# Transformer block on 8 cores: scores on alternating row halves, up-stage loads on one queue, last up units and first down blocks by token halves

## Chip, cores and metric

One Trainium2 chip, 8 cores, each on its own 1024 tokens, with no exchange between them. The metric is the device time in microseconds (us) of the slowest core.

## The reference, cut to what matters

```python
h = rmsnorm(x, attn_norm_w)                  # x: layernorm of the input
qkv = bitlinear(h, qkv_w)                    # q, k rotated by rope
scores = einsum('bnhqd,bnhkd->bnhqk', qb, kb) * scale      # causal, in 8 blocks of 256 tokens
ctx = softmax(scores) @ v
x1 = x + bitlinear(ctx, o_w)
gate, val = split(rmsnorm(x1, ffn_norm_w) @ ffn_up_w.T)
y = x1 + bitlinear(silu(gate) * val, ffn_down_w)           # then x + y, and a second, ternary FFN
# bitlinear(x, w): x by token and w as a whole are rounded to integers,
# x to 127 / max|x|, w to -1, 0, 1 by 1 / mean|w|; the product is scaled back
```

## The kernel before

Each core runs one program, written by hand for five engines and tied by semaphores; there is no scheduler. An array `arena` holds all of SBUF, `pall` all of PSUM as eight banks of 512 fp32 columns; tiles are views at fixed offsets, so a new owner of a place waits for the old one.

*Prologue* (0 to about 193 us). The 48 units of 1 MB of the qkv weight are read once to sum their absolute values. Most sums run on ScalarE (L872), those whose numbers stand in the list `MD` on VectorE (`mean_sum`, L1091), unit 47 by halves on both. VectorE also normalises the 8 row tiles; TensorE transposes them (L472), VectorE copies them to `actT` (`ln_copies`, L1102). VectorE builds a diagonal of token scales (`diag`, L1085, semaphore `sh_dg`), which two fp32 matmuls with ones (L489, semaphore `sh_bc`) spread over the partitions for the rope tables. The closing sum `csum` of all unit sums gives the scale, and with it the weights are rounded: one pass times the scale plus a constant on VectorE (`first_pass`) or ScalarE (L893), one Sign on ScalarE (L914, L962).

*QKV, attention, o* (to about 748 us). The work is cut into slots `s`, one output tile of 16 matmuls of 512 columns each. In 32 slots TensorE first runs a score block (`scores`, L507 to L513): for each of two heads `h`, that lie in partitions 0 to 63 and 64 to 127 in two parts `j`, the products of 256 and of 128 columns, and the mask added by a matmul with the identity. A head has its own bank. Row maxima, exponentials, transposes and the product with v follow in the next slots. SyncE loads weights into six staging buffers `fst` in a fixed order.

*Up* (to 1218.5 us). 64 units of 128 output rows, gate and value by turns, each over two token halves `th` (`up_half`, L673); a half is 16 matmuls. GpSimd's queue loads the units with a cast to bf16 into four buffers `upr` (L422), a buffer being free when unit n-4 is done. In the same queue stand, from unit 9 on, at each second unit, a row tile of x (L428) and a store of its sum with the attention result (`x2_store`, L409), each behind a wait for VectorE's addition `x2_add`. SyncE's queue loads the 32 down units of 1 MB a first time (L394), and ScalarE sums them (`dn_mean`, L987), spread by a formula over its 64 Silus (L994). VectorE multiplies gate and value into `sv_t(m)` (semaphore `up_sv`) and keeps the running maximum `maxacc` (`up_max`). At unit 58 TensorE waits for the down sum `csum_d` (L668).

*Turn to down.* After the last up half TensorE transposes the maxima (L691), VectorE makes the scales of all 1024 tokens, TensorE spreads them (L696), VectorE copies them to `cbc` (L1405). Then VectorE rounds the 32 blocks `sv_t(k)`: a multiplication (L1085) and an add and subtract of the constant 1.5 x 2^23 (L1082, semaphore `dn_rnd`). SyncE loads the down units again (L403), ScalarE rounds them (L1001, and the Sign at L1007, semaphore `dn_q`), and TensorE takes the units n in order (L710): a unit is four blocks k times eight token tiles `tc`, 32 matmuls. The first eight units make the first quarter of the output.

```python
for w in range(3):
    for qd in range(8):
        n = 8 * w + qd
        e.wait_ge(S("dn_q"), n + 1)
        for tc in range(NTC):
            if w == 0 and tc == 0:
                e.wait_ge(S("dn_rnd"), 4 * qd + 4)
```

The second FFN follows (L780, L821) to the end.

## Time and profile before

| | |
|---|---|
| runs of before | 2938.03, 2935.18, 3408.62 us; median 2938.03 |
| the profiled execution | 2934.11 us; span of its slowest core (core 2) 2932.5 us |
| spans of all cores | 2912.8 to 2932.5 us |
| granted TensorE clock of the cores | 0.989 to 0.993 |
| TensorE busy in the span | 2690.8 us (92%) |
| VectorE, ScalarE busy | 1886.8 us (64%), 1499.3 us (51%) |

All rows below are of core 2. One run of the three stands far above the other two; the two agree within 0.1%. Busy shares are means over stages with different limits, so the stages are read apart. Times in rows count from the span's start.

### The profile page before, as it was taken

To read this page: it belongs to the slowest core of one execution; us is meant where nothing else is said; L and a number is where in the kernel's file an instruction comes from. 1 tells how busy PE (TensorE), PEld (TensorE's weight loads), DVE (VectorE), ACT (ScalarE), POOL (GpSimd) and SP (SyncE) were. 2 spreads that over 40 slices of the span, in tenths; PEclk is the share of its full clock that TensorE was granted. 3 is DMA by queue.
4 is the path that set the end of the run, shared out by engine and by line. 5 is a ranking of instruction groups with operands and counts; after the bars stand their busy time and mean duration, and the time that the engine had idled before them with its cause. 6 is when DMAs were issued, how large, how long until landed. Compare 5 with 4: busy or idle time off the path is not lost.

```text
span 2932.5 us, 45496 instructions; the slowest of 8 cores (2912.8 to 2932.5 us)
## 1 busy us (share of the span) xinstructions
PE 2690.8 (92%) x16366; PEld 1418.8 (48%) x16366; DVE 1886.8 (64%) x2765; ACT 1499.3 (51%) x1418; POOL 117.8 (4%) x192
## 2 busy tenths in 40 slices
PE   1159999999998999799999999999999999999999
PEld 0024444454443444344444444444444446888887
DVE  4659776675333222471568888888888886777776
ACT  4674675543222222366346666666666665445543
POOL 0000000000011000010000000000000000010000
PEclk9999999999999999899999999999999999999999
DMA  9987755223499777375434444444444444454452
GB/s 295 344 283 244 255 177 168 87 73 87 109 245 244 178 175 179 99 257 182 172 131 144 144 144 143 139 139 142 143 144 141 141 139 156 173 192 170 171 173 102
DMA packets 87486, 500.31 MB, mean 171 GB/s; under 512 B 9905, under 2 KB 18225, under 8 KB 36961
## 3 DMA queue, kind: packets, MB, share of 16 engines
q1 hardware_dynamic: 61170, 387.15, 39.1%
q0 software_dynamic: 22640, 85.08, 12.0%
...
q14 instruction: 84, 0.69, 0.1%
...
## 4 chain that ended last, share of the span: by engine, by line
PE 82%; DMA 9%; DVE 4%; issue 3%; ACT 1%; DVEq 0%; SPq 0%; ACTq 0%; POOL 0%; POOLq 0%
PE pall L780 31%; PE pall L821 15%; PE pall L673 12%; PE pall L632 6%; DMA arena<-wqkv_u 4%; PE pall L710 4%; PE pall L601 3%; PE pall L649 3%; PE pall L733 2%; DMA arena<-x 2%; DMA arena<-wdn_u 2%; PE pall L753 2%; DVE arena L1085 1%; DVE arena L1082 1%; PE pall L472 1%
## 5 line engine op out<-in xcount | busy, mean ns | idle before, releaser
L1085 DVE TENSOR_TENSOR arena<-arena 128x2048 bf16<-128x2048 bf16 (+3 forms) x744 | 846.9, 1145 | 113.3 <-DVE arena L1085 35.7
L780 PE MATMUL pall<-arena 128*128 128x512 bf16 x4096 | 915.4, 380 | 3.6 <-DVE arena L1085 2.6
L780 PEld LDWEIGHTS pall<-arena 128*128 128x128 bf16 x4096 | 385.2, 98 | 468.3 <-issue 31.4
L1021 ACT ACTIVATE arena<-arena 128x2048 bf16<-128x2048 f32 x192 | 364.7, 1899 | 200.4 <-DVE arena L1085 200.4
L821 PE MATMUL pall<-arena 128*128 128x256 bf16 x4096 | 466.4, 273 | 0.0
L673 PE MATMUL pall<-arena 128*128 128x512 bf16 x2048 | 449.0, 382 | 17.0 <-DMA arena<-wup_u 16.4
L821 PEld LDWEIGHTS pall<-arena 128*128 128x128 bf16 x4096 | 396.5, 98 | 58.1 <-issue 12.4
L1085 DVE TENSOR_TENSOR arena<-arena,pall 128x512 f32<-128x512 f32 (+1 forms) x322 | 209.1, 683 | 293.1 <-PE pall L673 273.5
L1026 ACT ACTIVATE arena<-arena 128x2048 bf16<-128x2048 f32 x192 | 365.5, 1904 | 35.3 <-PE pall L821 34.6
L673 PEld LDWEIGHTS pall<-arena 128*128 128x128 bf16 x2048 | 201.2, 98 | 263.4 <-issue 27.1
L1039 ACT ACTIVATE pall<-arena 128x512 f32<-128x512 bf16 x128 | 77.0, 601 | 343.7 <-DVE arena L1085 337.3
L632 PE MATMUL pall<-arena 128*128 128x512 bf16 x1024 | 231.8, 381 | 0.0
L472 PE MATMUL pall<-arena 128*128 128x128 bf16 x576 | 51.2, 241 | 164.2 <-DVE arena L1081 160.7
L1081 DVE TENSOR_SCALAR arena<-pall 128x128 bf16<-128x128 f32 (+1 forms) x193 | 64.5, 334 | 201.5 <-PE pall L743 201.5
L710 PE MATMUL pall<-arena 128*128 128x512 bf16 x768 | 168.5, 382 | 12.2 <-DVE arena L1082 12.2
L994 ACT ACTIVATE arena<-pall 128x512 f32<-128x512 f32 x64 | 37.9, 595 | 240.4 <-PE pall L673 240.3
L1088 DVE SCALAR_TENSOR_TENSOR arena<-arena 128x128 bf16<-128x128 f32 (+4 forms) x272 | 143.6, 537 | 26.6 <-ACT arena L956 4.9
L1091 DVE TENSOR_REDUCE arena<-pall 128x32 f32<-128x256 f32 (+4 forms) x258 | 114.3, 454 | 66.7 <-PE pall L513 63.1
L632 PEld LDWEIGHTS pall<-arena 128*128 128x128 fp8e4 x1024 | 98.5, 98 | 109.8 <-issue 2.2
L472 PEld LDWEIGHTS pall<-arena 128*128 128x128 bf16 x576 | 43.3, 109 | 183.8 <-issue 172.4
L914 ACT ACTIVATE arena<-arena 128x2048 fp8e4<-128x2048 f32 x63 | 124.6, 2000 | 14.4 <-DVE arena L1082 12.7
L710 PEld LDWEIGHTS pall<-arena 128*128 128x128 bf16 x768 | 75.2, 98 | 106.5 <-issue 18.3
...
## 6 DMA issues: line engine op xcount, KB each, us to landing
arena<-wgu_u SPq DMA_DIRECT2D x128, 1024.0 KB, 5.2
arena<-wqkv_u SPq DMA_DIRECT2D x64, 1024.0 KB, 9.1
arena<-wdn_u SPq DMA_DIRECT2D x64, 1024.0 KB, 6.2
arena<-wpr_u SPq DMA_DIRECT2D x64, 1024.0 KB, 5.0
arena<-wo_u SPq DMA_DIRECT2D x32, 1024.0 KB, 7.6
arena<-wup_u POOLq DMA_DIRECT2D x64, 512.0 KB, 6.9
arena<-wqkv_u ACTq DMA_DIRECT2D x24, 1024.0 KB, 13.1
arena<-x SPq DMA_DIRECT2D x16, 1024.0 KB, 9.4
```

The costliest lines, as they stand in the source:

```text
L472: i = e.transpose(dst[:, j * 128:(j + 1) * 128], src[:, j * 128:(j + 1) * 128], identb)
L632: mm = e.matmul(pm[s % 4][:], kc(tern[n % 8])[:, k, :], actT[:, k, th * 4:th * 4 + 4, :].rearrange("p t c -> p (t c)"), start=k == 0, stop ...
L673: mm = e.matmul(pm[up_bank(u, th)][:], kc(upr[u % 4])[:, k, :], actT[:, k, th * 4:th * 4 + 4, :].rearrange("p t c -> p (t c)"), start=k == ...
L710: mm = e.matmul(pm[tc][:], svq_t(k)[:, tc * 128:(tc + 1) * 128], dnq[qd][:, kk * 512:(kk + 1) * 512], start=k == 0, stop=k == DN_K - 1)
L780: mm = e.matmul(pm[o % 5][:], kc(wqg[u % 3])[:, k, :], svq_t(k)[:, th * 512:(th + 1) * 512], start=k == 0, stop=k == KD - 1)
L821: mm = e.matmul(pm[tc // 2][:, (tc % 2) * 256:(tc % 2 + 1) * 256], h2_t(8 * ch + kk)[:, tc * 128:(tc + 1) * 128], kcu(u, wqg[u % 3])[:, kk ...
L914: e.activation(out=oq[n] if kind == "or" else tern[n % 8], in_=src, func=AF.Sign, bias=cNMAG, saturate=False).then_inc(S("rnd"), 1)
L1021: e.activation(out=wab[u % 2], in_=stg[n % 2], func=AF.Abs).then_inc(S("tw_abs"), 1)
L1026: e.activation(out=wqg[u % 3], in_=stg[u % 2], func=AF.Sign).then_inc(S("tw_sgn"), 1)
L1085: return e.tensor_tensor(out=out, in0=a, in1=b, op=op)
L1088: return e.scalar_tensor_tensor(out=out, in0=a, scalar=sc, in1=b, op0=op0, op1=op1)
L1091: return e.tensor_reduce(out=out, in_=in_, axis=AX.X, op=op, apply_absolute_value=absval)
```

## The change

Four edits.

1. *Prologue.* Unit 46 leaves `MD`, so ScalarE sums it. The diagonal, the copies of the last row tile and the two fp32 matmuls leave the path to the closing sum: the copies stand behind VectorE's pass of unit 1, the diagonal behind that of unit 3, the matmuls at the start of slot 2. Staging buffer 4 lies where the diagonal lies, and its first load now waits for them.
2. *Scores.* The masks come first, by one matmul per head over both places; then the products, the two heads by turns.
3. *Up-stage loads.* x tiles and x2 stores move from GpSimd's to SyncE's queue and are spread from VectorE step 2 to 14 (`XA`, before 3 to 10); the first 12 down sums come every 2.5 Silus and the other 20 every 1.2 (`DM_AT`, before all every 1.7).
4. *Turn.* Units 60 to 63 run token half 0 first, then half 1; the scale of each half is made on its own, that of half 0 while half 1 of the last three units runs. The first 12 blocks are rounded and multiplied by halves (down units 0, 1, 2 for half 0, then for half 1). Of the blocks 13, 16, 19, 22, 25, 28, VectorE does only the multiplication; ScalarE adds and subtracts the constant behind its Signs of down units 5 to 8. `rounds(j0, j1)` is the old rounding loop over half blocks.

```diff
     def up_o(u, th):
 
-        if u < 4:
-            return 4 * th + u
+        if u < 4 or u >= 60:
+            return 2 * (u - u % 4) + 4 * th + u % 4
...
+    def one_half(m):
+        return m < 2 or m >= 30
...
+    DN_H = 12
...
+    DN_A = list(range(DN_H + 1, 29, 3))
+    dtmp_a = PV(192, 128, T, F32)
...
+    XA = [2 + 7 * t // 4 for t in range(NTC)]
+    DM_AT = [3 + 5 * n // 2 if n < 12 else 33 + 6 * (n - 12) // 5 for n in range(NDN)]
+    UP_LOADS = [(DM_AT[n - 1] + 0.5 if n else -1, "d", n) for n in range(NDN)]
+    UP_LOADS += [(2 * XA[t - 1] + 2.7 if t else -0.5, "x", t) for t in range(NTC)]
+    UP_LOADS += [(2 * XA[t] + 2.6, "s", t) for t in range(NTC)]
+    UP_LOADS = [(kind, i) for _, kind, i in sorted(UP_LOADS)]
...
-    MD = [5 * t + (3 if t % 2 else 4) for t in range(NTC)] + [44, 46]
+    MD = [5 * t + (3 if t % 2 else 4) for t in range(NTC)] + [44]
...
+            elif q == 4:
+                e.wait_ge(S("sh_bc"), 2)
...
-        for n in range(NDN):
-            if n:
-                e.wait_ge(S("dn_abs"), n)
-            e.dma_start(out=stg[0], in_=wdn_u[n]).then_inc(S("dm_ld"), 16)
+        for kind, i in UP_LOADS:
+            if kind == "d":
+                if i:
+                    e.wait_ge(S("dn_abs"), i)
+                e.dma_start(out=stg[0], in_=wdn_u[i]).then_inc(S("dm_ld"), 16)
+            elif kind == "s":
+                e.wait_ge(S("x2_add"), i + 1)
+                x2_store(e, i)
+            else:
+                if i:
+                    e.wait_ge(S("x2_add"), i)
+                e.dma_start(out=stg[1], in_=x_in[i * 128:(i + 1) * 128, :]).then_inc(S("xa_ld"), 16)
...
-            if n >= 9 and n % 2:
-                t = (n - 9) // 2
-                if 0 < t <= NTC:
-                    e.wait_ge(S("x2_add"), t)
-                if t < NTC:
-                    e.dma_start(out=stg[1], in_=x_in[t * 128:(t + 1) * 128, :]).then_inc(S("xa_ld"), 16)
-                if 0 < t <= NTC:
-                    x2_store(e, t - 1)
...
-        e.wait_ge(S("sh_dg"), 1)
-        for h in range(2):
-            e.matmul(pm[6 + h][:], ones128, diag[:, h * 512:(h + 1) * 512], start=True, stop=True).then_inc(S("sh_bc"), 1)
...
+            k0 = 256 * b
             for h in range(2):
-                hs = slice(64 * h, 64 * h + 64)
-                k0 = 256 * b
-                for j in range(2):
+                e.matmul(pall[:, 2048 + 512 * h:2560 + 512 * h].rearrange("p (i c) -> p i c", i=4)[:, 0:3:2, :], identb,
+                         maskb.unsqueeze(1).broadcast_to([128, 2, 128]), start=True, stop=False, skip_group_check=True)
+            for j in range(2):
+                for h in range(2):
+                    hs = slice(64 * h, 64 * h + 64)
                     e.matmul(pm[4 + h][:, 128:384], q[j][hs, k0 + 128:k0 + 256], q[2 + j][hs, k0:k0 + 256],
-                             start=j == 0, stop=False, skip_group_check=True)
-                e.matmul(pm[4 + h][:, 256:384], identb, maskb, start=False, stop=False, skip_group_check=True)
-                for j in range(2):
-                    e.matmul(pm[4 + h][:, 0:128], q[j][hs, k0:k0 + 128], q[2 + j][hs, k0:k0 + 128],
                              start=False, stop=False, skip_group_check=True)
-                mm = e.matmul(pm[4 + h][:, 0:128], identb, maskb, start=False, stop=True, skip_group_check=True)
+            for j in range(2):
+                for h in range(2):
+                    hs = slice(64 * h, 64 * h + 64)
+                    mm = e.matmul(pm[4 + h][:, 0:128], q[j][hs, k0:k0 + 128], q[2 + j][hs, k0:k0 + 128],
+                                  start=False, stop=j == 1, skip_group_check=True)
             mm.then_inc(S("at_s"), 1)
 
         def turn_p(n):
...
+            if s == 2:
+                e.wait_ge(S("sh_dg"), 1)
+                for h in range(2):
+                    e.matmul(pm[6 + h][:], ones128, diag[:, h * 512:(h + 1) * 512], start=True, stop=True).then_inc(
+                        S("sh_bc"), 1)
...
+                if k == 4 and middle is not None:
+                    middle(0)
...
+        def max_turn(h):
+            e.wait_ge(S("up_max"), 62 + 2 * h)
+            for j in range(4):
+                mm = e.transpose(pm[4 * h][:, j * 128:(j + 1) * 128], maxacc[:, (h * 4 + j) * 128:(h * 4 + j + 1) * 128],
+                                 identf)
+            mm.then_inc(S("mx_tr"), 1)
+
+        def max_cast(h):
+            e.wait_ge(S("mx_dg"), h + 1)
+            e.matmul(pm[4 * h + 1][:], ones128, dgm[h], start=True, stop=True).then_inc(S("mx_bc"), 1)
+
+        for u in range(4, 60):
             up_half(u, 0)
             up_half(u, 1)
-
...
-        e.wait_ge(S("up_sv"), 64)
-        e.wait_ge(S("up_max"), 64)
-        for b in range(2):
-            for j in range(4):
-                mm = e.transpose(pm[b][:, j * 128:(j + 1) * 128], maxacc[:, (b * 4 + j) * 128:(b * 4 + j + 1) * 128],
-                                 identf)
-            mm.then_inc(S("mx_tr"), 1)
-        e.wait_ge(S("mx_dg"), 1)
-        for b in range(2):
-            e.matmul(pm[2 + b][:], ones128, dtmp[0][:, b * 512:(b + 1) * 512], start=True, stop=True).then_inc(
-                S("mx_bc"), 1)
-
...
+        def down_tile(n, tc):
+            for kk in range(4):
+                k = 4 * (n % 8) + kk
+                mm = e.matmul(pm[tc][:], svq_t(k)[:, tc * 128:(tc + 1) * 128],
+                              dnq[n % 8][:, kk * 512:(kk + 1) * 512], start=k == 0, stop=k == DN_K - 1)
+            mm.then_inc(S("dn_t"), 1)
+
+        for th in range(2):
...
+                e.wait_ge(S("dn_rnd"), rounded(4 * n + 3, th))
+                for tc in range(4 * th, 4 * th + 4):
+                    down_tile(n, tc)
+                if th == 0 and n == 0:
+                    max_turn(1)
+                if th == 0 and n == 1:
+                    max_cast(1)
+        for n in range(DN_H // 4, 24):
+            e.wait_ge(S("dn_q"), n + 1)
+            if n < 8:
+                round_wait(e, 4 * n, 4 * n + 4, 1)
...
-            if ndm < min(NDN, (i - 2) * NDN // 54):
+            if ndm < NDN and DM_AT[ndm] <= i:
...
-                e.wait_ge(S("dn_t"), 8 * (n - 7))
+                e.wait_ge(S("dn_t"), down_done(n - 8, 7))
             e.activation(out=dnq[n % 8], in_=stg[n % 2], func=AF.Sign, bias=cNMAG).then_inc(S("dn_q"), 1)
+            for a in {5: (0,), 6: (1,), 7: (2, 3), 8: (4, 5)}.get(n, ()):
+                e.wait_ge(S("dn_ta"), a + 1)
+                A(e.activation(out=dtmp_a, in_=dtmp_a, func=AF.Identity, bias=cMAG))
+                A.wait()
+                e.activation(out=svq_t(DN_A[a]), in_=dtmp_a, func=AF.Identity, bias=cNMAG).then_inc(S("dn_ra"), 1)
...
-        e.wait_ge(S("const_ld"), 80)
-        tt(diag.rearrange("p (t f) -> p t f", t=8), identf.unsqueeze(1).broadcast_to([128, 8, 128]),
-           inv_sh.unsqueeze(2).broadcast_to([128, 8, 128]), ALU.mult).then_inc(S("sh_dg"), 1)
-        ln_copies(NTC - 1)
-        mean_sum(46)
...
+        first_pass("u", 1, "qkv")
+        ln_copies(NTC - 1)
+        for n in range(2, 4):
             first_pass("u", n, "qkv")
+        e.wait_ge(S("const_ld"), 80)
+        tt(diag.rearrange("p (t f) -> p t f", t=8), identf.unsqueeze(1).broadcast_to([128, 8, 128]),
+           inv_sh.unsqueeze(2).broadcast_to([128, 8, 128]), ALU.mult).then_inc(S("sh_dg"), 1)
         C(ts(a_q, inv_sh, isw["qkv"]))
...
+        def scale_made(h):
+            e.wait_ge(S("mx_tr"), h + 1)
+            c = slice(4 * h, 4 * h + 4)
+            C(red(mxt[:, c], pm[4 * h].rearrange("p (t f) -> p t f", t=4), ALU.max))
...
+            tt(dgm[h].rearrange("p (t f) -> p t f", t=4), identf.unsqueeze(1).broadcast_to([128, 4, 128]),
+               c8[:, c].unsqueeze(2).broadcast_to([128, 4, 128]), ALU.mult).then_inc(S("mx_dg"), 1)
+
+        def scale_cast(h):
+            e.wait_ge(S("mx_bc"), h + 1)
+            C(e.tensor_copy(cbc[:, 512 * h:512 * h + 512], pm[4 * h + 1][:]))
+            C.wait()
+
...
+        def last_gate(i):
+            m, th = SV_ORDER[i]
+            cs = slice(th * 512, (th + 1) * 512)
+            e.wait_ge(S("up_silu"), i + 1)
+            e.wait_ge(S("up_mm"), up_o(2 * m + 1, th) + 1)
+            tt(sv_t(m)[:, cs], sg[i % 2], pm[up_bank(2 * m + 1, th)][:], ALU.mult).then_inc(S("up_sv"), 1)
...
+        scale_made(0)
+        last_gate(62)
+        scale_cast(0)
+        rounds(0, 6)
+        last_gate(63)
+        rounds(6, 8)
+        scale_made(1)
+        rounds(8, DN_H)
+        scale_cast(1)
+        rounds(DN_H, 2 * DN_H)
+        c, made = 2 * DN_H, None
+        for k in range(DN_H, DN_K):
+            if k in DN_A:
+                a = DN_A.index(k)
+                if a:
+                    e.wait_ge(S("dn_ra"), a)
+                tt(dtmp_a, sv_t(k), cbc, ALU.mult).then_inc(S("dn_ta"), 1)
```

TensorE, the first score block and what follows it. Before:

```order
L632 MATMUL pall<-arena 128x512 x128
L507 MATMUL pall<-arena 128x256 x2
L509 MATMUL pall<-arena 128x128
L511 MATMUL pall<-arena 128x128 x2
L513 MATMUL pall<-arena 128x128
L507 MATMUL pall<-arena 128x256 x2
L509 MATMUL pall<-arena 128x128
L511 MATMUL pall<-arena 128x128 x2
L513 MATMUL pall<-arena 128x128
L632 MATMUL pall<-arena 128x512 x24
```

and now, with the two fp32 matmuls (L616) some slots ahead of it:

```order
L655 MATMUL pall<-arena 128x512 x32
L616 MATMUL pall<-arena 128x512 x2
L655 MATMUL pall<-arena 128x512 x96
L686 MATMUL pall<-arena 128x512 x128
L549 MATMUL pall<-arena 128x2x128 x2
L554 MATMUL pall<-arena 128x256 x4
L559 MATMUL pall<-arena 128x128 x4
L686 MATMUL pall<-arena 128x512 x24
```

Twelve matmuls in two runs by head have become ten in three runs by kind, and the fp32 matmuls stand inside the stream.

TensorE from the last up units (L673, now L729) to the down units (L710, now L764). Before:

```order
L673 MATMUL pall<-arena 128x512 x192
L691 MATMUL pall<-arena 128x128 x8
L696 MATMUL pall<-arena 128x512 x2
L710 MATMUL pall<-arena 128x512 x768
```

and now:

```order
L742 MATMUL pall<-arena 128x128 x4
L729 MATMUL pall<-arena 128x512 x20
L748 MATMUL pall<-arena 128x512
L729 MATMUL pall<-arena 128x512 x28
L764 MATMUL pall<-arena 128x512 x16
L742 MATMUL pall<-arena 128x128 x4
L764 MATMUL pall<-arena 128x512 x16
L748 MATMUL pall<-arena 128x512
L764 MATMUL pall<-arena 128x512 x736
```

The transposes and the spreading matmul have become two of each, one pair inside the up units, one inside the first down units.

GpSimd's queue in the up stage, before:

```order
L422 DMA arena<-wup_u 128x2048 x10
L428 DMA arena<-x 128x2048
L422 DMA arena<-wup_u 128x2048 x2
L428 DMA arena<-x 128x2048
L409 DMA x_hbm<-arena 1024x1x256
L422 DMA arena<-wup_u 128x2048 x2
```

and SyncE's queue now (GpSimd's is `wup_u` 64 times):

```order
L442 DMA arena<-wdn_u 128x2048
L449 DMA arena<-x 128x2048
L442 DMA arena<-wdn_u 128x2048 x2
L464 DMA x_hbm<-arena 1024x1x256
L449 DMA arena<-x 128x2048
L442 DMA arena<-wdn_u 128x2048
```

## Rows read from the trace of the kernel before

**Rows 1.** The page, the chain that ended last, by engine.

```profile
PE 82%; DMA 9%; DVE 4%; issue 3%; ACT 1%; DVEq 0%; SPq 0%; ACTq 0%; POOL 0%; POOLq 0%
```

**Rows 2.** Windows: length, busy PE, PEld, DVE, ACT, POOL, granted clock, DMA share, GB/s.

```profile
185.00:190.00 5.00, 3.75 (x4) 1.17 (x4) 4.82 (x6) 0.00 (x0) 0.00 (x0) 1.00 1.02 355
260.00:300.00 40.00, 38.93 (x233) 18.41 (x234) 38.47 (x54) 18.87 (x40) 0.00 (x0) 1.00 0.60 208
340.00:380.00 40.00, 40.00 (x221) 18.80 (x220) 29.35 (x46) 24.77 (x35) 0.00 (x0) 1.00 0.71 245
934.00:938.00 4.00, 4.00 (x14) 1.50 (x13) 0.00 (x0) 2.00 (x2) 0.00 (x0) 0.67 1.02 291
1000.00:1100.00 100.00, 100.00 (x465) 45.34 (x464) 27.18 (x43) 23.60 (x30) 7.41 (x14) 1.00 0.70 171
```

**Rows 3.** Timeline of the prologue's end: start, duration, instruction, [idle before it].

```profile
182.93 1.06 ACT L872 ACTIVATE arena<-arena 128x1024 bf16<-128x1024 f32 x1 [0.64 <-DMA arena<-wqkv_u]
...
184.05 1.21 DVE L1085 TENSOR_TENSOR arena<-arena 128x1024 f32<-128x1024 f32 x1
185.18 1.28 DVE L1102 COPY arena<-pall 128x1024 bf16<-128x1024 bf16 x2
...
185.41 3.75 PE L489 MATMUL pall<-arena 128*128 128x512 f32 x4 [5.68 <-DVE arena L1085]
...
186.38 3.40 DVE L1091 TENSOR_REDUCE arena<-arena 128x1 f32<-128x2048 f32 x2
```

**Rows 4.** Timeline of TensorE in one score block.

```profile
307.10 0.39 PE L507 MATMUL pall<-arena 64*128 64x256 bf16 x2
307.42 0.23 PE L509 MATMUL pall<-arena 128*128 128x128 bf16 x1
307.58 0.28 PE L511 MATMUL pall<-arena 64*128 64x128 bf16 x2
307.79 0.23 PE L513 MATMUL pall<-arena 128*128 128x128 bf16 x1
307.96 0.39 PE L507 MATMUL pall<-arena 64*128 64x256 bf16 x2
```

**Rows 5.** Timeline of TensorE in the second FFN, matmuls on 32-column tiles.

```profile
1606.81 0.42 PE L733 MATMUL pall<-arena 128*32 128x256 bf16 x8
```

**Rows 6.** TensorE's waits in the up stage: total, times, longest.

```profile
PE pall L673 <- DMA arena<-wup_u: 16.4, 6, 5.1
```

**Rows 7.** DMA: issues in 820 to 935, in 1000 to 1180; q1 over the span.

```profile
arena<-wdn_u SPq DMA_DIRECT2D x8, 1024.0 KB, 12.5
...
arena<-wup_u POOLq DMA_DIRECT2D x14, 512.0 KB, 22.0
...
arena<-wdn_u SPq DMA_DIRECT2D x16, 1024.0 KB, 6.2
...
q1 hardware_dynamic: 61170, 387.15, 39.1%
```

**Rows 8.** Timeline from the last up matmul into the down stage.

```profile
1218.47 2.00 ACT L1007 ACTIVATE arena<-arena 128x2048 bf16<-128x2048 f32 x1 [4.28 <-PE pall L673]
1218.48 0.69 DVE L1085 TENSOR_TENSOR arena<-arena,pall 128x512 f32<-128x512 f32 x1 [2.77 <-PE pall L673]
...
1220.29 1.29 DVE L1088 SCALAR_TENSOR_TENSOR arena<-arena 128x512 f32<-128x512 f32 x2
...
1226.30 3.75 PE L696 MATMUL pall<-arena 128*128 128x512 f32 x4 [3.51 <-DVE arena L1085]
...
1235.17 0.69 DVE L1082 TENSOR_SCALAR arena<-arena 128x1024 bf16<-128x1024 f32 x1
1235.96 1.23 DVE L1085 TENSOR_TENSOR arena<-arena 128x1024 f32<-128x1024 f32 x1
...
1239.86 22.83 PE L710 MATMUL pall<-arena 128*128 128x512 bf16 x96 [9.81 <-DVE arena L1082]
...
1291.24 1.30 DVE L1082 TENSOR_SCALAR arena<-arena 128x1024 bf16<-128x1024 f32 x2
```

153 lines of the change are left out of this document (94 added, 59 removed).

## Prediction

> **What bounds the kernel now.** I read the views in this order: the chain that ended last, the busy time by windows, TensorE's waits stage by stage, the DMA queues, the timeline at four places. The chain is 82% TensorE [rows 1]: where TensorE streams without a gap, only fewer or faster matmuls help; where it waits, the wait's last cause counts. In 340 to 380 and 1000 to 1100 us it is busy all the time at the granted clock 1.00 (2.4 GHz), 465 matmuls in 100 us, 0.215 us each [rows 2]. The reader should see four places that differ: the end of the prologue, where VectorE holds the last sum; the score blocks, where TensorE pays for small matmuls; the first third of the up stage, where it waits for DMA; and the turn from up to down, where VectorE rounds. The change touches exactly these four, and from the middle of the down stage on it changes nothing.
>
> **Part A, prologue.** VectorE spends 1.21 us on the diagonal, 1.28 on two copies, and 3.40 on two sums before the closing sum [rows 3]. Of these the diagonal, the copies and the 2048-wide sum (3.40 less about 1.15 for the half-wide one, 2.25) leave: 4.7 us at most. But ScalarE takes unit 46 over. It started its last half unit at 182.93 (1.06 us, no load of unit 46 before it) [rows 3]; one more pass costs it about 2 us, and unit 46 may land late, as the DMA share there is 1.02 [rows 2]. The load cannot have landed after 186.38, when VectorE took it without a wait. So ScalarE is done between 186 and 189.7, and the closing sum comes 0 to 4 us earlier; I take 2.2. In return the two fp32 broadcasts (L489), which ran at 185.41 while TensorE had nothing else to do, now stand in slot 2 of a gapless stream. They took 3.75 us [rows 3] with the clock granted at 1.00 [rows 2], so nothing suggests that they shrink. Bounds: 0 (if TensorE would have waited there) to 3.75; I take 3.75. The copies that move behind the first unit's rounding, and the load into the fifth of the six staging buffers, which now waits for the broadcasts, are hidden: that weight is used some slots later; uncovered, they cost about 1 and 4 us. A: +1.5 (from -4 to +3.75).
>
> **Part B, 32 score blocks.** A block is 12 matmuls in two equal halves, the second starting at 307.96, 0.86 after 307.10 [rows 4], so 1.7 us a block. Inside a half, two 64-row matmuls of 256 columns take 0.32 to the next start, a 128-wide mask 0.16 or 0.17, two 64-row matmuls of 128 columns 0.21. Streaming alone is 0.107 and 0.054 (0.215 for 512 columns), so each 64-row matmul pays 0.05 extra and each mask with its switch of tile height 0.11. The change makes 10 matmuls: two masks of 256 columns (0.21), one switch (0.11), four of 256 and four of 128 columns, whose neighbours now lie in different row halves. Three prices: nothing overlaps, 0.32 + 0.64 + 0.43 = 1.4, gain 0.3; each weight load hides under the neighbour, 1.0, gain 0.7; neighbours run side by side, 0.32 + 0.32 + 0.21 = 0.85, gain 0.85. The nearest row is the eight matmuls on 32-column tiles at 1606.81: they take 0.42 in all, and eight streams of 0.107 in a row would need 0.86 [rows 5]. Tiles on disjoint parts do overlap in this trace. I take 0.77 a block, between the last two: 24.6 for 32. Not all of it passes: in 260 to 300 us VectorE is busy 38.47 of 40 [rows 2], so some five blocks there give about half (2 us back); elsewhere it is at 29.35 of 40, and I leave 2 us for loads and exponentials that come late once TensorE is earlier. B: -20.5; 32 times 0.2 to 1.0 gives the bounds -6 to -31.
> The Trainium skill, "TensorEngine Tiling (Array Packing)", Key Properties, says that tiles work independently, weights and matmuls in parallel, and that a change of tiling mode drains the array. The eight matmuls on column tiles agree with the first half. By it alone a block would come near 0.7 us and B to about -28; by the drain alone only the fewer switches would count, about -10.
>
> **Part C, the up loads.** TensorE waits 16.4 us in six places for wup_u [rows 6]. In 820 to 935 us the wup_u loads take 22.0 us to land, wdn_u 12.5; in 1000 to 1180 wdn_u takes 6.2 [rows 7]. With four buffers a wup_u load has three units, 3 x 6.9 = 20.7 us, so 22.0 just misses. Demand: in 1000 to 1100 us, with up and down loads alone, the DMA share is 0.70 [rows 2]; there a down unit comes every 1.7 slots of 6.9 us. Before, a 1 MB row of x and a 1 MB store per 13.8 us come on top. Queue q1 moved 387.15 MB in 39.1% of the span, 3.0 us of all 16 engines a megabyte [rows 7]; so a down unit per 11.7 us is 0.25 of the 0.70, up is 0.45, and the two megabytes add 0.43: 1.13, more than there is. After: x and store per 24 us (0.24), a down unit per 17 us (0.17), up 0.45: 0.86. Also wup_u no longer stands on POOL's queue behind x2_add waits. I expect all six waits to go. After the longest one the clock is 0.67 over 4 us [rows 2], 1.3 us of work lost, which returns too. C: -17.7 (from -19 to 0; the second end if SP's queue makes new waits). What is late next: the wait for csum_d at unit 58, which stays.
>
> **Part D, the turn to down.** Before, VectorE's gate at 1218.48 marks the end of up; scale work runs to 1231; the rounding goes from 1235.17 (block 1) to 1291.24 (block 30), 29 steps of 1.93 us, and ends at 1292.5 [rows 8]. TensorE's last of eight down units (6.9 us each) starts then: 1299.5. After, TensorE inserts four transposes (0.5) and one fp32 broadcast (half of 3.75) before the end of up: 1220.9. The first scale is made under the last three up units, and its cast ends near 1216. A half block costs 0.64 (two 512-wide took 1.29) plus 0.4, about 1.05 against 0.97 for half of 1.93. So 24 half blocks 25.2, the last gate 2.2, the second scale 2.5 (less than the 3.51 before L696) and its cast 0.8, drains 1: VectorE has the twelve blocks at 1248. TensorE starts at 1223, after ScalarE's Sign (2.00) on the last up matmul, and keeps up until 1251.5. Unit 3 needs block 15, whose rounding comes after six multiplies (1.14 each net) and three roundings (0.79): 1257.3, a wait of 6. From there three blocks cost VectorE 3 x 1.14 + 2 x 0.79 = 5.0 against 5.2 on TensorE, so TensorE streams: five units, 34.5, end 1291.8. Gain 7.7. ScalarE gets 12 passes of about 1.1; its Signs run every 5 us against TensorE's 6.9, which covers them, and uncovered they cost up to 5. Bounds of D: -9 to 0; I take -7.
> The granted clock was 0.67 after a 5.1 us wait [rows 2, 6], and 96 matmuls after the wait at 1239.86 took 22.83, 2.2 above 96 x 0.215 [rows 8]. The Trainium skill, "TensorE: Matmul & The Clock Gate", What's actually happening, says that the throttled state is the default and activity releases it. By it the new 6 us wait costs up to 2 more, and D would be -5.
>
> **Sum.** +1.5 - 20.5 - 17.7 - 7 = -43.7. The profiled execution is 2934.1 us (span 2932.5); 2890.4. The median of the runs shown is 3.9 above it, the lowest 1.1; I say 2892.
>
> **Rivals.**
> (1) Row halves overlap little: B is -7 to -10, the time 2904. For: a 64-row matmul shows extra cost now. Against: rows 5.
> (2) The tight wdn_u loads: units 12 to 31 are summed every 1.2 slots, 8.0 us. A load of 6.2 plus the 2.1 pass is 8.3, so ScalarE drifts; its Silus come late, TensorE has seven half units (24 us) of bank slack. If loads land in 8 us, the drift is 19 x 2.1 = 40, and TensorE loses 16, C nearly gone: 2908.
> (3) Slower than before: the same mechanism with landing as in the full stretch, 12.5 us: 19 x (14.6 - 8.0) = 125, less 24: +101, in all 2993. It is slower at all from landings of 9.6 us, over 2% only from 12.7. For: SP's queue now holds x, stores and wdn_u. Against: x ends before unit 12 and the share is then 0.45 + 0.37.
> (4) More: pairs overlap fully (-31), no drift, D -9: 2876.
> (5) VectorE and ScalarE wait on each other over the six blocks, D is 0: 2899.
>
> **How the numbers follow.** Chances: forecast 0.58, (1) 0.15, (2) 0.08, (3) 0.03, (4) 0.10, (5) 0.06. 2% (about what a measurement of this kernel can tell from no change) is 59 us: 2879. Faster by over 2% needs most of (4): 0.10. Slower by over 2% needs 2997, the upper part of (3): 0.02. Within: 0.88. The range takes (1), (2), (5) and most of (4): 2875 to 2912.
>
> **What would show it.** Right: a score block is over 0.8 to 1.0 us after its first mask starts; no wait for wup_u over 1 us; the up stage some 18 us shorter; a TensorE wait of some 6 us before the fourth down unit; first eight down units end 72 to 74 us after the last up matmul; two fp32 matmuls in the third slot. Wrong: matmuls in the block still 0.11 and 0.16 apart; ScalarE waiting for wdn_u over 20 us past the first third of up, with Silus late; clock under 1.00 in new places; the gate multiply of the second half of up waiting for the x stores.

## The result, and the profile after

| | |
|---|---|
| runs of after | 2890.03, 2889.94, 3291.46, 2888.58 us; median 2889.94 |
| before, run beside it | 2938.03, 3408.62, 2935.18, 3200.46 us; median 2936.6 |
| after / before | 0.984, 95% interval 0.9811 to 0.9868: a gain of 1.3 to 1.9% |
| the profiled execution | 2890.03 us; span of its slowest core (core 0) 2888.5 us, before 2932.5 |
| spans of all cores | 2872.8 to 2888.5 us |

Some executions ran tens to hundreds of us longer with one die at a lower clock (0.86 in the changed kernel's of 3291.46); all medians and intervals here leave such executions out. The forecast was 2892 us, range 2875 to 2912. The time says little about the steps, since four terms add up to it. So each stage was measured on all eight cores, from the first or last matmul of one kind to that of the next, and the mean taken:

```
stage, mean us of 8 cores        before   after  change
start to first weight matmul      191.4   191.8    +0.4
to the first score block           57.6    59.5    +1.9
first to last score block         372.1   349.8   -22.3
to the first up matmul            121.6   121.7    +0.1
first to last up matmul           464.7   451.3   -13.4
to the down stage's 4th quarter   192.6   185.7    -6.9
to the second FFN                  68.0    68.9    +0.9
the rest                         1447.9  1447.7    -0.2
```

From the slowest core of before to that of after the same stages change by -1.1, +2.6, -21.8, +1.6, -19.3, -7.6, +1.9 and -0.3: -44.0 together. The mean core gains 39.5.

Two rows need a word. The last start of a score line before is that of the second head, 0.9 us into the last block; from block start to block start the third row is -21.4 and the fourth -0.8, and from the first block to the first up matmul both ways give -22.2. In the row to the second FFN each core stands at about 67.6 or 69.2, before as after: with the higher number, the half unit behind a wait of 2.51 us runs at the lower clock, 16 matmuls in 5.30 us instead of 3.62 (core 0, at 1418.15). Two cores stood so before, six do now; that makes the +0.9, in work that the change leaves alone.

The end of the prologue, a timeline of core 0, against [rows 3]:

```profile
182.65 3.41 DVE L1169 TENSOR_REDUCE arena<-arena 128x1 f32<-128x2048 f32 x2 [4.76 <-DMA arena<-wqkv_u]
...
185.33 1.91 ACT L945 ACTIVATE arena<-arena 128x2048 bf16<-128x2048 f32 x1 [2.62 <-DMA arena<-wqkv_u]
...
187.42 1.06 ACT L945 ACTIVATE arena<-arena 128x1024 bf16<-128x1024 f32 x1
...
188.68 0.20 DVE L1169 TENSOR_REDUCE arena<-arena 128x1 f32<-128x49 f32 x1 [2.61 <-ACT arena L945]
...
201.52 1.88 PE L616 MATMUL pall<-arena 128*128 128x512 f32 x4
203.24 2.97 PE L655 MATMUL pall<-arena 128*128 128x512 fp8e4 x13
```

Two loads end the waits here. VectorE stood idle 4.76 us before unit 44, and ScalarE 2.62 us before unit 46. The closing sum waits for ScalarE. The two broadcasts in the third slot cost 203.24 - 201.52 = 1.72 us, not 3.75.

A score block, timeline of TensorE on core 0, against [rows 4]:

```profile
251.58 0.38 PE L549 MATMUL pall<-arena 128*128 128x256 bf16 x2
251.90 0.39 PE L554 MATMUL pall<-arena 64*128 64x256 bf16 x4
252.13 0.28 PE L559 MATMUL pall<-arena 64*128 64x128 bf16 x4
252.33 1.04 PE L686 MATMUL pall<-arena 128*128 128x512 bf16 x4
```

From the first mask to the next weight matmul 0.75 us. Four products of 256 columns take 0.23, where four one after another would need 0.43. Before, a block took 1.62 (307.10 to the next weight matmul at 308.72).

TensorE's waits from 738 to 1240 us, against [rows 6]; DMA issues from 800 to 935 us, against [rows 7]; windows, against [rows 2]:

```profile
PE pall L764 <- DVE arena L1160: 11.0, 4, 5.3
PE pall L722 <- DVE arena L1169: 3.4, 1, 3.4
PE pall L764 <- ACT arena L1080: 2.4, 1, 2.4
PE pall L729 <- DVE arena L1237: 0.7, 1, 0.7
```

```profile
arena<-wup_u POOLq DMA_DIRECT2D x20, 512.0 KB, 9.3
arena<-wdn_u SPq DMA_DIRECT2D x8, 1024.0 KB, 10.3
```

```profile
260.00:300.00 40.00, 35.88 (x232) 17.51 (x230) 38.86 (x54) 18.77 (x40) 0.00 (x0) 1.00 0.66 226
934.00:938.00 4.00, 4.00 (x20) 1.76 (x19) 1.24 (x2) 0.00 (x0) 0.15 (x1) 1.00 0.95 239
1183.00:1188.00 5.00, 5.00 (x17) 1.98 (x16) 3.26 (x6) 3.51 (x2) 0.00 (x0) 0.66 0.78 231
1218.00:1222.00 4.00, 3.65 (x11) 1.44 (x12) 3.43 (x5) 3.91 (x4) 0.54 (x1) 0.61 0.63 226
```

No wait for `wup_u` is left; such a load lands in 9.3 us instead of 22.0. The wait for `csum_d` (L722) stays at 3.4. In the last two windows the clock is 0.66 and 0.61, as it was 0.67 in the stretch at 934 before. Both lie in the turn, the one behind the wait of 2.36 us ahead of the down stage, the other behind the wait of 5.31 (before, the slow stretch lay behind 9.81 [rows 8]).

TensorE in the turn, core 0, against [rows 8]:

```profile
1175.72 4.70 PE L729 MATMUL pall<-arena 128*128 128x512 bf16 x21
1182.77 5.30 PE L764 MATMUL pall<-arena 128*128 128x512 bf16 x16 [2.36 <-ACT arena L1080]
...
1195.36 3.61 PE L764 MATMUL pall<-arena 128*128 128x512 bf16 x16 [2.54 <-DVE arena L1160]
1201.16 3.61 PE L764 MATMUL pall<-arena 128*128 128x512 bf16 x16 [2.19 <-DVE arena L1160]
1205.69 7.35 PE L764 MATMUL pall<-arena 128*128 128x512 bf16 x32 [0.92 <-DVE arena L1160]
1218.35 8.40 PE L764 MATMUL pall<-arena 128*128 128x512 bf16 x32 [5.31 <-DVE arena L1160]
1226.91 103.33 PE L764 MATMUL pall<-arena 128*128 128x512 bf16 x478 [0.15 <-ACT arena L1085]
```

Up ends at 1180.4. The first 16 down matmuls take 5.14 us to the next start instead of 3.45. The fourth down unit waits 5.31 us and then needs 8.56 us to the next one's start instead of 6.9. Four more units of 32 x 0.2155 end the first quarter near 1254.5, 74.1 us after up.

### The profile page after: what moved, and what is told of

The parts are those of the page before. It is cut to its first block, busy times and chain, and to the rows that moved or that the text cites. A ratio compares the mean times of both kernels' runs of the same rounds, so it can differ in the third digit from the quotient of the medians.

```text
span 2888.5 us, 45464 instructions; the slowest of 8 cores (2872.8 to 2888.5 us)
## 1 busy us (share of the span) xinstructions
PE 2658.4 (92%) x16302; PEld 1409.3 (49%) x16302; DVE 1883.6 (65%) x2786; ACT 1515.0 (52%) x1432; POOL 106.3 (4%) x176
## 4 chain that ended last, share of the span: by engine, by line
PE 84%; DMA 7%; DVE 4%; issue 3%; ACT 1%; DVEq 0%; SPq 0%; POOLq 0%; ACTq 0%
PE pall L853 31%; PE pall L894 16%; PE pall L729 15%; DMA arena<-wqkv_u 5%; PE pall L764 5%; PE pall L686 5%; PE pall L655 3%; PE pall L703 3%; PE pall L806 2%; PE pall L826 2%; DMA arena<-x 1%; DVE arena L1163 1%; DVE arena L1169 1%; PE pall L519 1%; DVE arena L1160 1%
## 5 line engine op out<-in xcount | busy, mean ns | idle before, releaser
L1163 DVE TENSOR_TENSOR arena<-arena 128x2048 bf16<-128x2048 bf16 (+4 forms) x757 | 848.0, 1128 | 91.6 <-DVE arena L1163 35.1
L853 PEld LDWEIGHTS pall<-arena 128*128 128x128 bf16 x4096 | 384.7, 98 | 467.1 <-issue 29.0
L729 PE MATMUL pall<-arena 128*128 128x512 bf16 x2048 | 444.7, 380 | 0.7 <-DVE arena L1237 0.7
L894 PEld LDWEIGHTS pall<-arena 128*128 128x128 bf16 x4096 | 397.1, 98 | 58.6 <-issue 12.4
L1163 DVE TENSOR_TENSOR arena<-arena,pall 128x512 f32<-128x512 f32 (+1 forms) x322 | 209.0, 683 | 286.4 <-PE pall L729 279.7
L729 PEld LDWEIGHTS pall<-arena 128*128 128x128 bf16 x2048 | 200.6, 98 | 243.1 <-issue 3.7
L764 PE MATMUL pall<-arena 128*128 128x512 bf16 x768 | 170.1, 384 | 13.6 <-DVE arena L1160 11.0
L1166 DVE SCALAR_TENSOR_TENSOR arena<-arena 128x128 bf16<-128x128 f32 (+4 forms) x272 | 143.8, 537 | 27.1 <-ACT arena L1029 5.0
L519 PEld LDWEIGHTS pall<-arena 128*128 128x128 bf16 x576 | 43.3, 109 | 187.4 <-issue 175.8
L1160 DVE TENSOR_SCALAR arena<-arena 128x4 f32<-128x4 f32 (+6 forms) x168 | 102.2, 618 | 42.1 <-PE pall L792 12.3
```

The lines of the kernel that those rows point to most:

```text
L729: mm = e.matmul(pm[up_bank(u, th)][:], kc(upr[u % 4])[:, k, :], actT[:, k, th * 4:th * 4 + 4, :].rearrange("p t c -> p (t c)"), start=k == ...
L764: mm = e.matmul(pm[tc][:], svq_t(k)[:, tc * 128:(tc + 1) * 128], dnq[n % 8][:, kk * 512:(kk + 1) * 512], start=k == 0, stop=k == DN_K - 1)
L853: mm = e.matmul(pm[o % 5][:], kc(wqg[u % 3])[:, k, :], svq_t(k)[:, th * 512:(th + 1) * 512], start=k == 0, stop=k == KD - 1)
L894: mm = e.matmul(pm[tc // 2][:, (tc % 2) * 256:(tc % 2 + 1) * 256], h2_t(8 * ch + kk)[:, tc * 128:(tc + 1) * 128], kcu(u, wqg[u % 3])[:, kk ...
L1160: return e.tensor_scalar(out=out, in0=in0, scalar1=s1, scalar2=s2, op0=op0, op1=op1)
L1163: return e.tensor_tensor(out=out, in0=a, in1=b, op=op)
```

## The experiments

All were compared with before on the same chip, in three batches; the median of before was 2936.6 us beside the changed kernel, and 2934.0, 2937.4 and 2933.4 beside the batches. So a difference of some 3 us between two kernels' medians is not resolved where they come from different batches; the stages then say more. The stage means of the changed kernel, that each is set against, are those of the table above.

**The four parts, each undone in the changed kernel.** `no_pro` puts edit 1 back, `no_sc` edit 2, `no_ld` edit 3, `no_turn` edit 4. One line of each stands for it:

```diff
# no_pro
-    MD = [5 * t + (3 if t % 2 else 4) for t in range(NTC)] + [44]
+    MD = [5 * t + (3 if t % 2 else 4) for t in range(NTC)] + [44, 46]
# no_sc
-                e.matmul(pall[:, 2048 + 512 * h:2560 + 512 * h] ...
+                e.matmul(pm[4 + h][:, 256:384], identb, maskb, start=False, stop=False, skip_group_check=True)
# no_ld
-            if ndm < NDN and DM_AT[ndm] <= i:
+            if ndm < min(NDN, (i - 2) * NDN // 54):
# no_turn
-        for u in range(60, 64):
-            up_half(u, 0)
+        for u in range(4, NUP):
+            up_half(u, 0)
+            up_half(u, 1)
```

> The changed kernel with the prologue as before: VectorE sums unit 46, the diagonal and the last copies stand ahead of the closing sum, the two fp32 broadcasts run at about 185 us. Theory: this edit costs what the mean over cores shows between the first weight matmul and the first score block, 59.5 against 57.6 us, and gives nothing ahead of it (191.8 against 191.4). So this kernel is 2 us faster than the changed one, 2888; from the first weight matmul to the first score block 57.6. Rival: the edit gains ahead of the first matmul and the cores' scatter hides it; then the first weight matmul comes 2 to 4 us later than in the changed kernel and the time is 2890 or more. Also read: the two broadcasts, 3.75 us here if their pace hangs on what TensorE did before, 1.9 if on their place only in name.

> The changed kernel with the score blocks as before (twelve matmuls, head by head). Theory: the 32 blocks give 0.87 us each, and nearly all of it passes, so first to last score block takes 372 us again where the changed kernel takes 350, all other stages as there, time 2912. Rival: part of the 22 us comes from elsewhere (the loads of this stretch come in other places after the new prologue); then this kernel is under 360 there and the time near 2900.

> The changed kernel with the up-stage loads as before (x and its stores in GpSimd's queue, the old spacing). Theory: the waits for wup_u come back, 16 us in six places on the slowest core and 10 to 20 over the cores, and the up stage takes 466 us in the mean where the changed kernel takes 451; time 2906. Rival: the waits depended on what the other parts had changed (the stage starts 20 us earlier); then fewer come back, the stage is under 458 and the time under 2900.

> The changed kernel with the turn as before (whole units, one scale for all tokens, VectorE rounds all 32 blocks). Theory: from the last up matmul to the first matmul after the down stage's first three quarters 192.6 us again, where the changed kernel takes 185.7, while the up stage is 1.4 us shorter for want of the transposes and the broadcast inside it; net 5.5 us slower, time 2895.5. Rival: VectorE and ScalarE wait on each other and the turn gives nothing net: time 2890 to 2892.

| | median us | ratio to before | stage that moves, mean us | mean of all stages |
|---|---|---|---|---|
| no_pro | 2888.53 | 0.9825 (0.9748 to 0.9901) | 59.5 to 58.2 before the scores | 2877.0 |
| no_sc | 2911.64 | 0.9912 (0.9884 to 0.9940) | scores 349.8 to 373.2 | 2899.1 |
| no_ld | 2906.56 | 0.9895 (0.9857 to 0.9932) | up 451.3 to 467.4 | 2889.2 |
| no_turn | 2893.08 | 0.9843 (0.9784 to 0.9901) | turn 185.7 to 192.5, up 451.3 to 449.1 | 2880.2 |
| after | 2889.94 | 0.9840 (0.9811 to 0.9868) | | 2876.4 |

Scores and loads came as expected, 21.7 and 16.6 us. Of the prologue edit neither a gain nor a loss is resolved: without it the start was 0.5 us later and the stretch behind it 1.3 us shorter. The turn is worth 3.1 us in time and 3.8 on the mean core, between the two numbers on record. Set against before beside each, the four parts are worth 1.2, 24.3, 19.2 and 5.7 us of the whole 46.7. Up is 2.2 us shorter in `no_turn`: most of it is the four transposes (0.5), a wait of 0.5 ahead of them, and the fp32 matmul (0.86) that the change puts between up units. In `no_ld` TensorE again waited for the loads, which again landed late (waits in up, DMA issues from 820 to 935 us):

```profile
PE pall L722 <- DMA arena<-wup_u: 14.1, 6, 3.6
```

```profile
arena<-wup_u POOLq DMA_DIRECT2D x14, 512.0 KB, 21.7
```

**The order of the products.** `sc_by_head` keeps masks first, then takes the products of a kind by head instead of the heads by turns:

```diff
-            for j in range(2):
-                for h in range(2):
+            for h in range(2):
+                for j in range(2):
```

> The changed kernel with the ten matmuls of a score block in another order: both masks first as in the changed kernel, but then the two products of one head, the two of the other, and so on, so that neighbours lie in the same row half except once in each run of four. Theory: what makes the block short (0.75 us in the changed kernel against 1.62 before) is that matmuls on different row halves run side by side. Here only the middle pair of each four can, so a block takes about 0.32 + 0.37 + 0.26 = 0.95 and the stage from first to last score block 356 us where the changed kernel takes 350; time 2896. Rival 1: the fewer switches and the merged masks give it all; then the block stays at 0.75, the stage at 350, time 2890. Rival 2: nothing overlaps at all in this order, 1.4 us a block, 370, time 2909.

Median 2888.84 us, ratio 0.9833 (0.9805 to 0.9862), stage 349.0, a block 0.75: my theory, that neighbours in the program have to lie in different row halves, fell. The recorded starts of the four 256-column products are, in the changed kernel, 251.898, 251.901, 252.017, 252.020, and in `sc_by_head` 252.368, 252.374, 252.488, 252.494. They start in pairs in either order; the records do not say which head a start is of. What was left open is whether the pairs matter, or only that masks no longer stand between the products.

**The heads kept apart.** `sc_apart` puts each head's mask ahead of that head's products, still ten matmuls, and the other head's products never next to them:

```diff
             for h in range(2):
+                hs = slice(64 * h, 64 * h + 64)
                 e.matmul(pall[:, 2048 + 512 * h:2560 + 512 * h] ...
...
-            for j in range(2):
-                for h in range(2):
-                    hs = slice(64 * h, 64 * h + 64)
+                for j in range(2):
```

> The changed kernel, with the mask of a head right ahead of that head's four products, so that the two heads' products (rows 0 to 63, rows 64 to 127) are never neighbours; still ten matmuls. A block has 4 changes of tile height, the changed kernel 2, the kernel before 8. My theory, that products of the two row halves run side by side: without the overlap a head takes 0.11 for a change, 0.11 for the mask, 0.32 and 0.21 for the products, 0.7 to 0.75, a block 1.4 to 1.5 us, and the stage of score blocks is 349.8 + 32 x 0.7 = 370 to 372 us on the mean of the cores; time 2909 to 2912. Rival, that only changes of height cost: from 8 changes in 1.65 us and 2 in 0.75, 0.15 each, a block of 1.05 us, stage 359 us, time 2899.

Median 2903.33 us, ratio 0.9893 (0.9878 to 0.9909), stage 362.4: between the two, nearer the rival. Its block on core 0 (timeline of TensorE):

```profile
252.20 0.27 PE L550 MATMUL pall<-arena 128*128 128x256 bf16 x1
252.41 0.39 PE L553 MATMUL pall<-arena 64*128 64x256 bf16 x2
252.64 0.27 PE L556 MATMUL pall<-arena 64*128 64x128 bf16 x2
252.84 0.28 PE L550 MATMUL pall<-arena 128*128 128x256 bf16 x1
253.06 0.39 PE L553 MATMUL pall<-arena 64*128 64x256 bf16 x2
253.28 0.27 PE L556 MATMUL pall<-arena 64*128 64x128 bf16 x2
253.49 0.82 PE L683 MATMUL pall<-arena 128*128 128x512 bf16 x3
```

Inside a head the products stand 0.11 or 0.12 apart, hardly more than their columns take (0.107); the surplus is at the changes of tile height: 0.21 from a mask of 0.107, some 0.1 us a change. Two terms then come within 0.05 us of all three medians over the 32 blocks of the eight cores. Each kernel streams 16 times 0.054 us of columns, 0.86, of which the changed one runs 0.64 of products in two halves at once and pays 0.32; and a change of height costs 0.095. Before: 0.86 + 8 x 0.095 = 1.62, measured 1.62. Apart: 0.86 + 4 x 0.095 = 1.24, measured 1.29. After: 0.54 + 2 x 0.095 = 0.73, measured 0.75. So of the 0.87 us that a block gains, about 0.57 is six fewer changes of height and 0.32 is overlap. The split is a fit: the starts inside `sc_apart` bear out the price of a change, but before also had twelve matmuls and not ten, and no run changed that alone.

**Pace or queue of the up loads.** `ld_old_pace` keeps everything on SyncE's queue but at the old pace; `ld_old_queue` keeps the new pace but puts x and its stores back on GpSimd's queue, behind their waits:

```diff
# ld_old_pace
-    XA = [2 + 7 * t // 4 for t in range(NTC)]
-    DM_AT = [3 + 5 * n // 2 if n < 12 else 33 + 6 * (n - 12) // 5 for n in range(NDN)]
+    XA = [3 + t for t in range(NTC)]
+    DM_AT = [next(i for i in range(64) if (i - 2) * NDN // 54 > n) for n in range(NDN)]
# ld_old_queue, GpSimd's queue behind a wup_u load
+                e.wait_ge(S("x2_add"), t)
+                if t < NTC:
+                    e.dma_start(out=stg[1], in_=x_in[t * 128:(t + 1) * 128, :]).then_inc(S("xa_ld"), 16)
+                x2_store(e, t - 1)
...
```

> The changed kernel with x loads and x2 stores in SyncE's queue as there, but with the old spacing (one x tile at each of VectorE's steps 3 to 10, a down sum every 1.7 Silus). Theory of demand: x, its stores, up and down units together ask for 1.13 of the DMA engines over 110 us; the queue does not matter, so the waits for wup_u come back and the up stage takes 460 to 468 us in the mean over cores (changed kernel 451, loads as before 467); time 2900 to 2906. Rival, the queue: wup_u stood behind waits for x2_add in GpSimd's queue, and with the queue free it is always loaded in time; then the stage stays at 451 to 454, time 2890 to 2893.

> The changed kernel with the new spacing, but x loads and x2 stores in GpSimd's queue again, between the wup_u loads. Theory of demand: the spacing is what counts; the up stage takes 451 to 454 us in the mean, time 2890 to 2893. Rival, the queue: waits come back though demand is below 1, the stage takes 458 or more, time 2897 or more.

The old pace: ratio 0.991 (0.9881 to 0.9939), up 470.3 us on the mean. The old queue: 2889.71 us, 0.9835 (0.9813 to 0.9857), up 451.5. The second came as expected; the first lies 2 us above its 460 to 468, and 3 above `no_ld`, which has the old pace in the old queue. With the new pace the queue makes no difference, so the pace is what gains. With the old pace on SyncE's queue the waits have other names (core 1):

```profile
PE pall L729 <- DVE arena L1163: 10.0, 3, 5.0
...
PE pall L729 <- ACT arena L1067: 4.3, 2, 3.1
```

TensorE now waits for the gate multiply and the Silu, probably because VectorE and ScalarE stand behind late x rows and down units, as ScalarE is seen to do in `ld_sums_old` below. Who is named differs with the queue; the shortage is the same.

**One pace at a time.** `ld_x_old` takes only the first of those two `-`/`+` pairs, `ld_sums_old` only the second.

> The changed kernel, but the x rows and the stores of their sums come at the pace of before (one of each per 13.8 us), the down sums at the new one (one per 17 us at first). Demand theory: 0.45 for up, 0.43 for x and stores, 0.17 for down, 1.05 of the DMA engines, still more than there is: up stage 458 to 466 us (451.3 in the changed kernel, 470.3 with both old paces), time 2897 to 2905. Rival, that the pace of the down sums decides: 451 to 453 us, time 2890.

> The changed kernel, but the down sums come at the pace of before (one per 1.7 Silus all the time), x rows and stores at the new one (one of each per 24 us). Demand theory: 0.45 + 0.24 + 0.25 = 0.94, under what there is: up stage 451 to 454 us, time 2890 to 2893. Rival, that the down sums have to be thin in the first third as well: 458 us or more, time over 2896.

Old x pace: 2896.18 us, 0.9868 (0.9853 to 0.9884), up 455.6 on the mean. Old sums: 2893.07 us, 0.9861 (0.9844 to 0.9879), up 455.9. Both are off the numbers of the demand theory, the first below its stage, the second above. The first and last up matmul of each core show why a mean is a poor summary here:

```
up stage, us       core 0      1      2      3      4      5      6      7
after               451.0  451.0  451.5  451.7  450.8  452.5  450.9  451.0
ld_x_old            455.2  453.5  453.5  455.2  457.2  461.0  458.3  451.0
ld_sums_old         461.4  460.7  451.0  451.0  458.6  461.6  451.5  451.0
ld_old_pace         475.1  472.7  471.9  470.5  468.3  464.8  467.8  471.3
```

In `ld_sums_old` four cores pay some 7 to 10 us and four nothing. On core 1 the loss is mainly one wait: ScalarE stands for a down unit, its Silu comes late, TensorE runs out of banks (waits in up; timeline of ScalarE). Cores 0, 4 and 5 show the same single wait, of 7.5, 4.9 and 7.1 us:

```profile
PE pall L729 <- ACT arena L1067: 7.6, 1, 7.6
```

```profile
881.92 1.91 ACT L1060 ACTIVATE arena<-arena 128x2048 f32<-128x2048 f32 x1 [16.77 <-DMA arena<-wdn_u]
...
910.18 1.91 ACT L1060 ACTIVATE arena<-arena 128x2048 f32<-128x2048 f32 x1 [16.28 <-DMA arena<-wdn_u]
...
927.69 1.91 ACT L1060 ACTIVATE arena<-arena 128x2048 f32<-128x2048 f32 x1 [15.03 <-DMA arena<-wdn_u]
```

That is the mechanism of rival (2), ScalarE's Silus behind its down sums, but while x rows and their stores still run, not past them. In `ld_x_old` TensorE waits for VectorE (L1163, its multiply), 1.1 to 5.7 us on seven cores and not at all on the eighth. Demand under 1 on average does not keep them away; both paces had to be thinned.

The sums of demand are estimates. The DMA share that the windows show for 800 to 935 us, lowest to highest core, is 0.97 to 1.01 before, 0.98 to 1.01 in `ld_old_pace`, 0.95 to 0.98 in `ld_x_old`, 0.91 to 0.96 in `ld_sums_old` and 0.89 to 0.94 in the changed kernel. The order is that of the sums (1.13, 1.13, 1.05, 0.94, 0.86), the spread much smaller: the changed kernel too leaves the DMA engines little room. And in `ld_sums_old` the cores that lose stand lower (0.91 to 0.93) than those that do not (0.94 to 0.96), so the share alone does not tell who waits.

**ScalarE's six blocks.** `turn_no_act` gives them back to VectorE:

```diff
-    DN_A = list(range(DN_H + 1, 29, 3))
+    DN_A = []
```

ScalarE's loop over these blocks is emptied with it.

> The changed kernel with VectorE rounding all twenty whole blocks, ScalarE none. Theory: the halves and the early scale give the turn its gain; from the twelfth block on VectorE needs 1.93 us a block and TensorE 1.73, so the eighth unit starts 38.7 + 0.7 us after the last half block, at about 1248.6 by the changed kernel's trace where that starts it at 1247.5: the turn is 1 us longer (186.8 in the mean against 185.7 from the last up matmul to the fourth quarter), time 2891. Rival: the six blocks on ScalarE carry most of the gain; then the turn is 190 or more and the time 2894.5 or more.

2890.93 us, 0.9839 (0.982 to 0.9859), turn 185.7 as in the changed kernel, where 186.8 was expected. Timeline of TensorE, core 4:

```profile
1218.23 22.53 PE L764 MATMUL pall<-arena 128*128 128x512 bf16 x96 [5.06 <-DVE arena L1160]
1241.43 88.87 PE L764 MATMUL pall<-arena 128*128 128x512 bf16 x411 [0.67 <-DVE arena L1160]
```

Without the help a wait of 0.67 us stands ahead of the seventh unit, where the changed kernel has one of 0.15 ahead of the fifth. VectorE alone makes four blocks in 7.7 us against TensorE's 6.9 a unit. Over the three units behind the fourth it would fall 2.4 us back, but the slow clock in the fourth, which cost 1.7 us in the changed kernel and is seen here too (0.59 in 1218 to 1222), puts TensorE back as well. The help also has a price: VectorE waits for ScalarE's blocks, 0.47, 1.47 and 0.54 us in the changed kernel.

**The prologue without its cost.** `pro_idle` puts diagonal and copies into VectorE's wait before unit 44, and the broadcasts behind the diagonal:

```diff
+        e.wait_ge(S("const_ld"), 80)
+        tt(diag.rearrange("p (t f) -> p t f", t=8), ...).then_inc(S("sh_dg"), 1)
+        ln_copies(NTC - 1)
         mean_sum(44)
...
-            if s == 2:
-                e.wait_ge(S("sh_dg"), 1)
```

> The changed kernel, but the diagonal and the last copies stand ahead of VectorE's sum of unit 44, where VectorE waited 4.76 us for a load, and the two fp32 broadcasts follow the diagonal, ahead of the first weight matmul; ScalarE keeps unit 46. My theory, that the loads of the last units and ScalarE set the closing sum and not VectorE: the closing sum stays at 188.7 us and the first weight matmul at 191.8 us on the mean of the cores, the broadcasts are hidden again (at their slow pace, 3.7 us), and the stretch from the first weight matmul to the first score block loses their 1.7 us: 59.5 to 57.8; time 2888 against 2890. Rival: VectorE's work or the fp32 matmuls delay the closing sum by 1 us or more, start at 193, no gain in all.

Median 2885.31 us, ratio 0.9832 (0.9817 to 0.9848); mean of all stages 2873.0. The stretch to the first score block is 57.7 against 59.5, the first weight matmul at 190.7. Core 3 (timeline):

```profile
177.91 3.72 PE L536 MATMUL pall<-arena 128*128 128x512 f32 x4
...
180.49 3.41 DVE L1167 TENSOR_REDUCE arena<-arena 128x1 f32<-128x2048 f32 x2 [1.58 <-DMA arena<-wqkv_u]
...
183.16 1.91 ACT L943 ACTIVATE arena<-arena 128x2048 bf16<-128x2048 f32 x1 [2.48 <-DMA arena<-wqkv_u]
```

The loads still end the waits. Of the gain, the 1.8 us of the third slot are the edit's; the earlier start of 1.1 lies within what that moment moves by from run to run (189.9 to 192.3 over these kernels). It has the lowest median of the study, 4.6 us below the changed kernel's, but before was 3.2 us faster in its batch as well, and the two intervals overlap; so it is shown by its stage and not by its time.

## Where the prediction held, and which steps failed

The sum was -43.7 and the slowest core's span fell by 44.0. That closeness is luck: D gave 1.6 us less than said and the stages behind B and D took back 3.5, while B gave 1.3 more and C nearly 4; and the mean core, which the waits were not read on, gained 39.5. The mechanisms of B, C and D were right, and their sizes off. The step that failed in its reasoning is in A, the price of the broadcasts.

- **A, prologue, +1.5 said.** On the slowest core +1.5, on the mean +2.3, by two errors that nearly cancel. The step that failed first is the broadcasts' price, 3.75 said, 1.72 measured. "With the clock granted at 1.00 [rows 2], so nothing suggests that they shrink" was wrong, because that 1.00 was not a reading: in the trace of before, core 2, the first record of TensorE's clock stands at 189.1 us, and the broadcasts ran from 185.41 to 189.16, ahead of it. A broadcast in the stream takes 0.86 us, one after idle time 1.86; the last section shows that the latter is the pace of the lower clock. The other step that failed is "the closing sum comes 0 to 4 us earlier; I take 2.2": the first weight matmul is 1.1 earlier on the slowest core, 0.4 later on the mean. VectorE's chain was shortened, but ScalarE took the last whole unit, and that unit landed at 185.3. I had the bound from VectorE's side (not after 186.38) and the DMA share of 1.02 [rows 2], and did not draw the end of it: where the DMA engines are full the last loads end the sum, whichever engine sums. That moment scatters, though: it is 191.4 and 192.3 on the mean in the two kernels with the old prologue (before, `no_pro`), and 191.0 on average over the eleven with the new one (189.9 to 191.9). So the edit may give about 1 us there, not shown apart from the scatter; 2.2 was too high in any case.
- **B, scores, -20.5 said, -22.3 measured.** The block was put at 1.7 before and 0.85 after at best, gain 0.77 taken; it is 1.62, 0.75 and 0.87. The first comes from doubling a half of 0.86, but the second half needs only 0.76 to the next weight matmul. The price of a change of height (0.11 said, 0.095 fitted) was near; "each 64-row matmul pays 0.05 extra" was not a price of the matmul, but of the change behind it, and so fell away: in `sc_apart` products of 256 and 128 columns follow each other at 0.12 and 0.055 at most, and the next 128-row matmul at 0.15. The reason given, neighbours in different row halves, is not needed in program order. 32 blocks give 52.4 - 25.3 = 27.1 us on the mean core, and 22.2 arrive at the first up matmul: 4.9 leak, 4 said. In 260 to 300 us TensorE is busy 35.88 instead of 38.93 with VectorE at 38.86, which is the predicted place. The Trainium skill, "TensorEngine Tiling (Array Packing)", Key Properties, says both that tiles work independently and that a change of mode drains the array. The trace agrees with both, 0.32 and about 0.57 us a block, and neither alone gives the time: its -28 is near what the blocks save before the leak, 27.1. Its -10 counted one change for each mask, four before and one after, where there are eight and two: by the fitted price the fewer changes alone are 32 x 0.57 = 18.
- **C, up loads, -17.7 said.** All six waits went, as did the slow clock at 934. The slowest core's stage fell by 19.3 although 2.2 us of edit 4 now lie in it, so -21.5; the mean core's by 15.6, and undoing the part costs 16.6 us in time. The waits were read on the slowest core only, and the cores range from 459.1 to 470.3 before. The demand sum named the right cause (queue excluded, pace shown), but 1.13 against 0.86 does not work as a threshold at 1: at 0.94 half the cores still lose 7 to 10 us, and the changed kernel's share is 0.89 to 0.94 and not 0.86.
- **D, turn, -7 said, about -5 measured.** The stage gives 6.9, the inserted matmuls take 2.2 back in up; undoing the whole part costs 3.1 in time, 5.7 against before beside it, and 3.8 on the mean core. The wait of 6 before the fourth unit is 5.3. The working gives 70.9 us from the last up matmul to the end of the eighth unit (the list of signs says 72 to 74), measured 74.1. Two terms carry the 3.2. VectorE is done with the twelve blocks 28.8 us after up and not 27.1: its 24 half blocks take 26.4 and not 25.2, and the second scale 0.5 more, as VectorE waits 2.17 us for transposes that stand behind 16 down matmuls at the lower clock. And the clock after the wait of 5.31 costs 1.7; it was put beside the sum as the page's result and not into it. The Trainium skill, "TensorE: Matmul & The Clock Gate", What's actually happening, has it that activity releases a throttled default; the window at 1218 with 0.61 after 5.3 us idle agrees, and its -5 was the better number. ScalarE's six blocks, in the working the reason why TensorE streams from the fourth unit on, are worth 0.7 us of wait at most.
- **Rivals.** (1), little overlap, did not happen. The nearest run is `sc_apart`, without overlap but with four changes of height instead of two: a stage shorter by 9.7. (2) and (3) did not happen in the changed kernel. ScalarE waits 93.0 us for `wdn_u` past 940, 8.6 at most, but these waits lie in its idle time, and no Silu is late enough for TensorE: the first half of that sign for "wrong" was seen, the second not. Of the other signs, "clock under 1.00 in new places" was seen inside the turn (0.66 at 1183, 0.61 at 1218), and the block of 0.75 lies under the 0.8 to 1.0 named as right. (4) is near for the blocks, 27.1 of its 31, but not for the stage or for D (and its own terms add up to 2879, not 2876). (5) is near the truth for the six blocks alone.
- **What can be told from no change.** The prediction put this at about 2% (59 us) and gave 0.88 to a change within it. The interval, 0.9811 to 0.9868, is 0.6% wide, so the gain of 1.6% that it forecast is clear of no change.
